# Mixture of experts with 64-row, 64-column stationary tiles in place of 32-wide ones

### Which function is being tuned?

```
def kmoe(x_flat, W_router, A, B, scale, bias, d_in1, d_in2, d_out1, d_out2, top_k):
    logits = x_flat @ W_router.T
    vals, idx = jax.lax.top_k(logits, top_k)          # 64 experts, 2 choices
    probs = jax.nn.softmax(vals, axis=-1)
    xs = x_flat.reshape(-1, d_in1, d_in2)             # up 32x32, down 64x64
    Ag = A[idx]
    Bg = B[idx]
    Y = jnp.einsum('nkoi,nij,nkpj->nkop', Ag, xs, Bg)
    out = jnp.einsum('nkop,nk->nop', Y, probs).reshape(-1, d_out1 * d_out2)
    return out * scale + bias
h = gelu(kmoe(x.reshape(-1, 1024), up, 32, 32, 64, 64, 2))
y = kmoe(h, down, 64, 64, 32, 32, 2)                  # 256 tokens of 1024
```

### What does the change do?

Stationary tiles of 32 columns become tiles of 64 columns in the router product of the down side, in `second_up`, `fetch_down` and `first_down`. In `first_up`, where each choice of a token had 32 rows of its own, the token matrix now stands in a block-diagonal tile of 64 x 64 (`tok` has a choice axis, with zeros off the blocks), so that one matmul does both choices. `second_down` contracts over 128 rows: `first_down` is evicted by ScalarE and VectorE, a half each, into a zeroed block layout (`apart`, in the memory of `tok`). `pre` and the small routing tiles move into other tiles' memory.

```
-        nc.gpsimd.memset(self.ones[:], 1.0).then_inc(chain, 1)
+        nc.gpsimd.memset(self.of_k[:], 0.0).then_inc(chain, 1)
+        pool.wait_ge(chain, CONSTANTS)
+        for g in range(4):
+            nc.gpsimd.memset(self.of_k[32 * g:32 * g + 32, g % 2:g % 2 + 1], 1.0).then_inc(self.ks_made, 1)
+        pool.wait_ge(self.ks_made, 4)
...
-            tok = sb(c, "tok", [P, P, D1])
+            tok = sb(c, "tok", [P, P, 2, D1])
             fa = sb(c, "fa", [P, P * F1])
             fb = sb(c, "fb", [P, P * F1])
             part = sb(c, "part", [P, 2, UP, F1])
-            pre = sb(c, "pre", [P, 2, F1, UP])
+            apart = tok[:, 4 * UP:8 * UP].rearrange("p (m l c) k i -> p m l c (k i)", m=2, c=2)
+            pre = lambda j: tok[:, UP * j:UP * (j + 1)].rearrange("p t k i -> p (t k i)").rearrange("p (q t) -> p q t", q=F1)
             hid = sb(c, "hid", [P, F1, P])
...
+            spare, used = part[:].rearrange("p m l o -> p (m l o)"), [0]
+
+            def small(n):
+
+                used[0] += n
+                return spare[:, used[0] - n:used[0]]
+
...
             def on_act_(job):
                 kind = job[0]
-                return kind in ("xt", "tok", "first_up") or job[:2] in (("fetch_up", 1), ("fetch_down", 0)) \
-                    or kind == "first_down" and job[1] % 2 == 1
+                return kind in ("xt", "tok", "first_up", "first_down") or job[:2] in (("fetch_up", 1), ("fetch_down", 0))
             on_act = [on_act_(job) for job in JOBS]
+            on_dve = [not who or job[0] == "first_down" for job, who in zip(JOBS, on_act)]
...
             def second_down_part(b, m):
                 for l, tp, at, e in places_down(m):
                     for k in range(2):
-                        for par in range(2):
-                            rows, out = slice(64 * par, 64 * par + 64), 32 * (2 * par + e)
-                            ins = nc.tensor.matmul(b[out:out + 32, at * D1:(at + 1) * D1], fb_dn[rows, tp, k, :],
-                                                   part[rows, m % 2, l, k * D1:(k + 1) * D1], start=k == 0, stop=k == 1)
+                        out = 32 * (2 * (m // 2 % 2) + e)
+                        ins = nc.tensor.matmul(b[out:out + 32, at * F1:(at + 1) * F1], fb_dn[:, tp, k, :],
+                                               apart[:, m % 2, l, k, :], start=k == 0, stop=k == 1)
                 return ins
...
                                 rows = slice(64 * par, 64 * par + 64)
-                                for x in range(2):
-                                    at = 64 * par + 32 * x
-                                    ins = nc.tensor.matmul(b[at:at + 32, 0:P], self.router_dn[rows, q, 32 * x:32 * x + 32],
-                                                           hid[rows, q, :], start=q == 0, stop=q == F1 - 1)
+                                ins = nc.tensor.matmul(b[rows, 0:P], self.router_dn[rows, q, :], hid[rows, q, :],
+                                                       start=q == 0, stop=q == F1 - 1)
...
                         for l in range(UP):
-                            for g in range(4):
-                                rows = slice(32 * g, 32 * g + 32)
-                                ins = nc.tensor.matmul(b[rows, l * F1:(l + 1) * F1], tok[rows, UP * j + l, :],
+                            for par in range(2):
+                                rows = slice(64 * par, 64 * par + 64)
+                                ins = nc.tensor.matmul(b[rows, l * F1:(l + 1) * F1],
+                                                       tok[rows, UP * j + l].rearrange("p k i -> p (k i)"),
                                                        fb_up[rows, UP * j + l, :], start=True, stop=True)
                     elif kind == "second_up":
                         j = job[1]
                         emptied(pe, ("first_up", j))
                         for l in range(UP):
-                            for x in range(2):
-                                for par in range(2):
-                                    rows, at = slice(64 * par, 64 * par + 64), 64 * par + 32 * x
-                                    ins = nc.tensor.matmul(b[at:at + 32, l * F1:(l + 1) * F1],
-                                                           fa_up[rows, UP * j + l, 32 * x:32 * x + 32],
-                                                           part[rows, j % 2, l, :], start=True, stop=True)
+                            for par in range(2):
+                                rows = slice(64 * par, 64 * par + 64)
+                                ins = nc.tensor.matmul(b[rows, l * F1:(l + 1) * F1], fa_up[rows, UP * j + l, :],
+                                                       part[rows, j % 2, l, :], start=True, stop=True)
...
                         for o in range(4):
                             for tab in (hm, lo):
-                                for g in range(4):
-                                    at = (4 * j + o) * F1 + 32 * (g % 2)
-                                    ins = nc.tensor.matmul(b[32 * g:32 * g + 32, o * 2 * P:(o + 1) * 2 * P], tab[:, at:at + 32],
-                                                           pick[:, 2 * (g // 2):2 * (g // 2) + 2, :].rearrange("e k t -> e (k t)"),
+                                for par in range(2):
+                                    at = (4 * j + o) * F1
+                                    ins = nc.tensor.matmul(b[64 * par:64 * par + 64, o * 2 * P:(o + 1) * 2 * P], tab[:, at:at + F1],
+                                                           pick[:, 2 * par:2 * par + 2, :].rearrange("e k t -> e (k t)"),
                                                            start=tab is hm, stop=tab is lo)
                     elif kind == "first_down":
                         m = job[1]
                         if m == 0:
                             all_emptied(pe, [("fetch_down", w, k) for w in range(2) for k in range(NU)])
                         for l, tp, _, _ in places_down(m):
-                            for x in range(2):
-                                for par in range(2):
-                                    rows, at = slice(64 * par, 64 * par + 64), 64 * par + 32 * x
-                                    ins = nc.tensor.matmul(b[at:at + 32, l * F1:(l + 1) * F1], hid[rows, 32 * x:32 * x + 32, tp],
-                                                           fa_dn[rows, tp].rearrange("p k o -> p (k o)"), start=True, stop=True)
+                            for par in range(2):
+                                rows = slice(64 * par, 64 * par + 64)
+                                ins = nc.tensor.matmul(b[rows, l * F1:(l + 1) * F1], hid[rows, :, tp],
+                                                       fa_dn[rows, tp].rearrange("p k o -> p (k o)"), start=True, stop=True)
                         ins.then_inc(filled, 1)
...
-                        if j >= 2:
-                            dve.wait_ge(gelu_done, j - 1)
                         bias = self.bias_up[:].unsqueeze(2).broadcast_to([P, F1, UP])
-                        ins = nc.vector.scalar_tensor_tensor(out=pre[:, j % 2], in0=b[:].rearrange("p (t q) -> p q t", q=F1),
+                        ins = nc.vector.scalar_tensor_tensor(out=pre(j), in0=b[:].rearrange("p (t q) -> p q t", q=F1),
                                                              scalar=self.scale_up[:], in1=bias, op0=ALU.mult, op1=ALU.add)
                     elif kind == "first_down":
                         m = job[1]
-                        ins = nc.vector.tensor_copy(part[:, m % 2].rearrange("p l o -> p (l o)"), b[:])
+                        if m == 0:
+                            dve.wait_ge(zeroed, 1)
+                        ins = nc.vector.tensor_copy(apart[64:P, m % 2, :, :, D1:2 * D1],
+                                                    b[64:P, :].rearrange("p (l k o) -> p l k o", k=2, o=D1))
                     elif kind == "second_down":
-                        bias = self.bias_dn[:].unsqueeze(1).broadcast_to([P, UP, D1])
-                        ins = nc.vector.scalar_tensor_tensor(out=yt[:, job[1]],
-                                                             in0=b[:, 0:BANK].rearrange("p (a o) -> p a o", o=D1),
-                                                             scalar=self.scale_dn[:], in1=bias, op0=ALU.mult, op1=ALU.add)
+                        y = job[1]
+                        rows = slice(64 * (y % 2), 64 * (y % 2) + 64)
+                        bias = self.bias_dn[rows, :].unsqueeze(1).broadcast_to([64, UP, D1])
+                        for g in range(2):
+                            ins = nc.vector.scalar_tensor_tensor(
+                                out=yt[rows, y // 2, g], in0=b[rows, :].rearrange("p (a g o) -> p a g o", g=2, o=D1)[:, :, g],
+                                scalar=self.scale_dn[rows, :], in1=bias, op0=ALU.mult, op1=ALU.add)
...
                     elif kind == "tok":
```

(90 more changed lines are left out.)

### What does the profiler show before the change?

The page is one execution under the profiler, slowest core; times in us unless marked ns, Lnnn a source line. Parts: engine busy times, 40 slices in busy tenths (PEclk is TensorE's granted clock), DMA queues, the critical chain, the costliest instruction groups (busy, mean ns, idle before and its releaser), DMA issues. The chain is left out here.

```text
span 1313.8 us, 43108 instructions
## 1 busy us (share of the span) xinstructions
PE 1011.9 (77%) x18770; PEld 521.5 (40%) x18770; DVE 748.5 (57%) x1412; ACT 555.4 (42%) x1045; POOL 222.7 (17%) x363
## 2 busy tenths in 40 slices
PE   3888888888888878656966778888888986657965
PEld 2512222222222223655866523333333233656855
DVE  6598787787877822311412877777777622311312
ACT  1106666666666675333200004556555462332200
POOL 4402236064220001000000522222211001000000
PEclk9759999999999999999987869999999588998988
DMA  7100000000000000000000370000000000000000
GB/s 161 34 0 1 1 9 9 1 8 8 0 1 0 0 1 1 4 4 4 4 4 4 93 100 1 9 10 6 5 9 9 9 9 9 4 4 4 4 12 28
DMA packets 77807, 19.39 MB, mean 15 GB/s; under 512 B 67712, under 2 KB 76928, under 8 KB 77248
## 3 DMA queue, kind: packets, MB, share of 16 engines
q1 hardware_dynamic: 76320, 16.39, 6.8%
q10 hardware_dynamic: 1312, 0.43, 0.2%
HBM read 9.48 MB, written 5.24 MB: 11 GB/s over the span
## 5 line engine op out<-in xcount | busy, mean ns | idle before, releaser
L775 ACT ACTIVATE probs<-score 128x512 f32<-128x512 f32 (+3 forms) x896 | 436.7, 553 | 348.8 <-PE score L623 214.5
L805 DVE TENSOR_REDUCE mx<-unit 128x1 f32<-128x1024 f32 x256 | 301.1, 1218 | 35.4 <-PE unit L687 34.8
L687 PE MATMUL unit<-kt,qt_max 56*128 56x512 bf16 (+3 forms) x896 | 251.9, 393 | 67.0 <-DVE mx L801 29.6
L623 PE MATMUL score<-qt,kt 56*128 56x512 bf16 (+3 forms) x896 | 269.5, 367 | 29.2 <-ACT probs L775 23.8
L650 PE MATMUL weighted<-probs,v_aug 128*32 128x512 f32 (+3 forms) x1792 | 225.5, 575 | 11.2 <-ACT ysum L765 7.1
L801 DVE CUSTOM_DVE_ANT_0 masked<-unit,late 128x128 bf16<-128x128 f32 (+7 forms) x256 | 183.5, 754 | 39.5 <-PE unit L687 37.2
L687 PEld LDWEIGHTS unit<-kt,qt_max 56*128 56x128 bf16 x896 | 54.1, 96 | 288.5 <-DVE mx L805 127.9
L623 PEld LDWEIGHTS score<-qt,kt 56*128 56x128 bf16 x896 | 71.0, 94 | 143.1 <-ACT probs L775 108.3
L1164 DVE SCALAR_TENSOR_TENSOR pre<-pair,scale_up,bias_up 128x1024 f32<-128x1024 f32 x16 | 20.5, 1283 | 101.0 <-PE pair L1046 101.0
L1182 ACT ACTIVATE part<-pair 128x1024 f32<-128x1024 f32 x24 | 24.6, 1023 | 126.4 <-PE pair L1070 101.1
L584 POOL COPY v_aug<-qkv 128x256 f32<-128x256 f32 x14 | 5.6, 402 | 385.5 <-PE weighted L650 385.5
(11 more groups left out here) (174 smaller groups left out, 1278.2 us busy)
## 6 DMA issues: line engine op xcount, KB each, us to landing
scratch_qkv<-rows SPq DMA_DIRECT2D x8, 384.0 KB, 3.1
qkv<-scratch_qkv SPq DMA_DIRECT2D x32, 96.0 KB, 3.1
x<-in_L_attn_a_x SPq DMA_DIRECT2D x4, 256.0 KB, 7.3
wd<-in_L_ffn_W_down SPq DMA_DIRECT2D x1, 1024.0 KB, 12.9
router_dn<-router_dn SPq DMA_DIRECT2D x1, 1024.0 KB, 6.8
scratch_y<-y SPq DMA_DIRECT2D x8, 128.0 KB, 4.5
yrows<-scratch_y SPq DMA_DIRECT2D x8, 128.0 KB, 2.1
out<-x SPq DMA_DIRECT2D x8, 128.0 KB, 1.9
```

The costliest lines, as they stand in the source:

```text
L623: ins = nc.tensor.matmul(score[u % 3][:, off:BANK], kt[par][rows, g // 2, kb * P:kb * P + P], qt[par][rows, g // 2, qh * BANK + off:(qh + ...
L687: ins = nc.tensor.matmul(ubuf[:, h:end], qt_max[rows, pair, t * P:t * P + P], kt[par_prep][rows, pair, h:end], start=True, stop=True)
L775: nc.scalar.activation(probs[:, u % NP, off:BANK], score[u % 3][:, off:BANK], ACT.Exp, scale=scale).then_inc(probs_ready, 1)
L805: nc.vector.reduce_max(mx[:, pair, t, g:g + 1], ubuf[:, 0:width], AXX).then_inc(unit_done, 1)
```

### How long did it take before?

| | |
|---|---|
| time, median of 3 runs | 1311.28 us (1304.47 to 1317.27) |
| the profiled execution's own time | 1315.59 us |
| its span | 1313.8 us, 43108 instructions |
| PE (matmul) | 1011.9 us, 77%, 18770 records |
| PEld (weight load) | 521.5 us, 40%, 18770 records |
| DVE | 748.5 us, 57% |
| ACT | 555.4 us, 42% |
| POOL | 222.7 us, 17% |
| queue q8, instruction | 138 packets, 2.26 MB |
| queue q14, instruction | 37 packets, 0.30 MB |
| first mixture | from about 513 to 720 us of the span |

### What was expected?

Instruction supply was taken to bound TensorE's two-step products; per mixture 29 (up) + 27 (down) + 2 (router product) - 3 (token copies), twice, gave 110 us off 1311, so 1202 us, between 1178 and 1245.

### Faster or slower?

The edit saved 5.0% of the run time.

The kernel after took 1249.1 us against 1314.3 us for the kernel before in the same comparison: a ratio of 0.950, with a 95% interval of 0.946 to 0.954. It is faster by 5%, some 65 us, where 110 us were forecast. The profiled execution has a span of 1243.4 us against 1313.8 us, 32927 instructions against 43108, and 13642 matmul records against 18770.

What follows compares the result with a forecast made beforehand.

Steps and rivals of the forecast that it cites:

- Supply of instructions bounds the two-step products: Up and down steps of both mixtures: TensorE gets one block of 128 records per 3.5 to 3.8 us, 28 to 30 ns per record.
- The up side saves 29 us: Up steps, each mixture: records halve from 2048 to 1024 at 28 to 30 ns; 25 to 27 us if streaming slows.
- The down side saves about 27 us: Down steps, each mixture: halved records save about 28 us as transposes stay, 25 to 27 if streaming slows; 27 entered the sum.
- The router product saves 0 to 7 us: Router product of the down side, 512 records in 14.4 us: limited by streaming, so it saves only 0 to 7 us.
- Token copies cost 3 us: ScalarE before the up fetch: each copy becomes four at 600 ns instead of one of 1025 ns; 3 us counted per mixture.
- Two 64-row tiles may not overlap: Strongest way to slower: records cost about 65 ns, both stages take 67 us, router product doubles, about 1365 us; slower given 0.05.

### Why the forecast had the direction right and the size wrong

**The main cause, stated outright.** In the kernel before, TensorE waited for its instructions in the two-step products; halving their number took 27 to 28 us off the up side of each mixture, 56 of the 68 us that the two traces differ by in the mixtures. On the down side the same halving gave 5 to 7 us, because the first down step's stationary tile is read with a stride of 512 bytes and, at 64 columns, costs 57 ns per record where a contiguous one costs about 30 ns. With that one tile read contiguously (of other values) the kernel took 1222.7 us in place of 1249.1 us.

**"Supply of instructions bounds the two-step products": right, and shown.** With half the moving columns in the up steps of the kernel before, and as many instructions, the first whole block of 128 records, at a granted clock of 1.00, took 1.30 us in place of 2.2 us, and the wait behind it grew from 1.4 us, the average of before, to 2.44 us. The stage stayed at 60 us, for most of it at half the clock, and the kernel took 1322.8 us against 1314.4 us, no difference within the interval. The trace of the kernel before shows the supply itself. This is its DMA view over the 14 us from 571 to 585 (GB/s in 40 slices, then the queue's packets, MB and share):

```profile
GB/s 0 0 47 0 0 0 0 0 0 0 0 0 0 0 47 0 0 0 0 0 0 0 0 47 0 0 0 0 0 0 0 0 0 47 0 0 0 0 0 0
...
q8 instruction: 4, 0.07, 1.9%
```

These are four instruction packets of about 16 KB. Over the fetch and the up steps (534 to 621.8 us) there were 24, one per 3.7 us, and one block of 128 loads and 128 matmuls ran for each. Over the whole run the kernel after has 40 packets fewer (98 for 138) and 10248 TensorE records fewer, 256 for each packet. The waits are named in the waits view of the kernel before, TensorE, over its up steps (us in total, times, longest):

```profile
PE pair L1046 <- issue: 12.3, 8, 1.9
PE pair L1037 <- issue: 9.1, 7, 1.8
```

That is 21.4 us of 58 in which the engine had nothing to do, 1.4 us for each of 15 waits. The Trainium skill, in "Runtime: NRT & Kernel Launch", section "Instruction fetch mechanics", says that instructions come in blocks of 16 KiB, 256 instructions, and that crossing a block is mostly hidden; this case agrees on the block and not on the hiding, with waits of 1.5 us on average (12.3 us in 8).

**"The up side saves 29 us": right within 2 us.** It went from 59.5 to 31.9 us in the first mixture, and the waits for instructions are gone. The records got longer, from 17 ns inside a block to 29 ns, as was allowed for. That the old time per record still fits is in part luck: packets now come one per 4.0 us (8 in 31.9 us) and TensorE does not wait for them, so the 29 ns are no longer those of the supply.

**"The down side saves about 27 us": the step that failed.** It saved 6.4 us by the windows (62.0 to 55.6). The forecast gave both sides one time per record, 28 to 34 ns, and no term to the load of the hidden tile. The rows of before could have warned. These are the loads of the first down step and of the second up step:

```profile
L1070 PEld LDWEIGHTS pair<-fa,hid 64*32 64x32 f32 x2048 | 45.8, 162 | 21.5 <-issue 21.2
L1046 PEld LDWEIGHTS pair<-part,fa 64*32 64x32 f32 x2048 | 35.2, 117 | 26.7 <-issue 25.5
```

The loads of the hidden tile averaged 162 ns, those of the other three steps 107 to 119 ns, but behind the supply of instructions this did not show in the time. Once twice as many columns were loaded per instruction the load became the bound: 57 ns per record with 64 moving columns and 57 ns with 32. It takes both the stride and the width. With the same width and neighbouring columns (of other values) a record took about 30 ns, and the stretch from the last fetch eviction to the end of the first mixture 42.5 us in place of 57.0 us. With the same stride and tiles of 32 columns a record took 18 ns inside a block, 37 ns for the same 64 columns. Put back to 32 columns, the step left the kernel at 1246.5 us, so in this step the change was worth nothing. The Trainium skill, in "Advanced Engine Details and Errata", section "SBUF Cachelines", says that SBUF has lines of 16 bytes and that an access which goes to another line each time pays for it. The hidden tile's floats lie 512 bytes apart, each in a line of its own, and the trace agrees in direction: 201 ns per load against 135 ns. The forecast also read the down side as waiting for no other engine; in the kernel before TensorE waited there 3.3 us of the 62.0 for evictions by ScalarE and VectorE.

**"The router product saves 0 to 7 us": the low end held.** 512 records in 14.4 us became 256 in 14.2 us. The two 64-row tiles stream 128 columns in 55 ns per record where four 32-wide tiles took 28 ns: half the records, twice the time. This stage was not waiting for instructions before, so there was nothing to win there.

**"Token copies cost 3 us": too much.** Each copy became four of 733 ns instead of one of 1025 ns, more than the 600 ns assumed, yet the start of each mixture with its fetch moved by +0.7 and -0.5 us. In the first mixture TensorE waited 1.9 us for the copies as the fetch began, and 0.7 us of that was left at its end; that the fetch made up for the rest because it is bound by its instructions is likely, but no run shows it.

**The sum.** Forecast: 29 + 27 + 2 - 3 per mixture, 110 us. Measured in the two traces: 33.8 us in the first mixture and 33.9 us in the second, of which the up side with the router product is 27.5 and 28.1. With the contiguous read the first mixture would have gained 14.5 us more. Of the 47 us between 1202 and 1249 us the strided load accounts for the 26 us that the contiguous read won; the rest is spread over the router product, the up side and the down side. With the stride gone, the down steps still took 41.1 us where 35 were forecast, and 4.4 us of them were waits for evictions, for which the forecast's time per record has no term.

**"Two 64-row tiles may not overlap": did not happen.** The record would have cost about 65 ns in the up steps; it cost 29.

**What stays open.** The contiguous read was of other values; a kernel with the hidden tensor laid out by token, which would also change how GELU writes it and how the router product reads it, was not tried. What sets the 29 ns of the up steps now, loads or streaming, was not separated either; the router product, whose records take 55 ns with 128 moving columns past a tile of the same size, where those of the up steps take 29 ns with 64, points to streaming. Why the stride costs so much in a tile of 64 columns and less in two of 32, and what other strides cost, no run shows.

### What carries over to other kernels?

When small matmuls cost the same whatever their size, with idle stretches put down to issue at even spacing, look at the instruction packets: fewer and larger instructions are then worth about what the waits show (here 21.4 us of waits, 27.6 us won), until the next bound. Before a tile is made wider, look at each stationary operand's stride and at the mean time of its weight load: a slow load that hides behind another bound can become the bound when the count is halved, as the first down step's did here. A stage with no idle time ahead of its records may gain nothing from fewer of them, like the router product here. And when a test takes columns away, look at the granted clock first: here half the columns at half the clock took as long as before, and only the stretch before the clock fell could decide.

### What did the runs show of the hardware?

- Records of a float32 step whose 64 x 64 stationary tile has its columns 512 bytes apart came at a pace of 57 ns, 0.9 ns per column, against about 30 ns for the same step with neighbouring columns and 18 ns for tiles of 32 columns with the same stride. With half the moving columns the pace of the 64-wide tile was the same at granted clocks of 0.92 and 0.50 (3.7 us for 64 records), so there it did not follow TensorE's clock; the second step, between such blocks, did follow it (1.9 us at 1.00, 3.3 us at 0.56).
- The granted clock was lower where fewer columns were streamed: with half the moving columns in the up steps it was 0.54 over that stage in place of 0.97, and with half the columns in the first down step 0.68 over the down steps in place of 0.94. In the second case taking streaming away made the neighbouring step slower.
- One TensorE instruction packet of 16 KB came per 3.7 us, for 128 loads and 128 matmuls. That is 29 ns per record, and a float32 matmul has two records. The stages that waited for nothing else took about that: 28 us for the 1024 records of the up fetch in both kernels, 59.5 us for the 2054 of the up steps before.
